# First pass of a two-layer graph kernel: some node differences on GpSimd, nodes of a quad in PSUM, statistics of six chunks on VectorE

### Which function is being tuned?

```python
h = relu(layernorm(x))
D = abs(h[:, :, None, :] - h[:, None, :, :])        # all pairs of nodes of a graph
p = einsum('bijc,oc->bijo', D, W1) + b1             # 64 outputs
p = (p - mean(p)) / sqrt(var(p) + EPS) * g1 + be1   # mean and variance over all pairs of all graphs
s = einsum('bijo,uo->biju', leaky(p), W2)[..., 0] + b2
A = softmax(where(adj > 0, s, NEG))
y = (A @ h) @ Wg.T + bg                             # then a batch norm, leaky, and
out = concat([h, leaky(bn(y))]) @ Wt.T + bt         # x = x + out
```

### What was edited?

The nodes of a quad are transposed a second time, into the PSUM bank (6 or 7 by turns) in which the node products stood, and from the second couple on VectorE takes one operand of its pairs from there and the other from `h_ext`. GpSimd makes the differences of chunks 1, 4 and 7 of each couple, both operands from SBUF. Chunks 1 and 4 are no longer made by maximum, so TensorE's form with node products is left for chunks 0, 3 and 6, and ScalarE takes the absolute value of five chunks. VectorE takes the statistics of chunks 1, 2, 3, 4, 6 and 7: of 2 and 7 from PSUM, of the others from the copy in SBUF that ScalarE makes, now without sum and square. Chunks 0 and 5 keep ScalarE's sum and square. The second pass still makes chunks 2 and 7 again, on VectorE from SBUF.

```diff
-MAXED = (0, 1, 3, 4, 6)
+MAXED = (0, 3, 6)
+POOLED = (1, 4, 7)
 PLAIN = (2, 7)
+COUNTED = (1, 2, 3, 4, 6, 7)
 KEPT = tuple(m for m in range(PER) if m not in PLAIN)
+TAKEN = tuple(m for m in range(PER) if m not in COUNTED)
+COPIED = tuple(m for m in COUNTED if m in KEPT)
+BY_DVE = tuple(m for m in range(PER) if m not in POOLED)
 LAG_COUNT = 3
+LAG_COPY = 5
-NORM_AT, TURN_AT, EXT_AT, NODE_AT, HIGH_AT, REST_AT, MID_AT, LOW_AT = 4, 5, 6, 7, 8, 13, 12, 18
+NORM_AT, TURN_AT, EXT_AT, NODE_AT, HIGH_AT, REST_AT, MID_AT, PLACE_AT, LOW_AT = 2, 3, 4, 5, 6, 10, 9, 11, 15
...
-        y_tile = psum[:, 7, 0:256]
+        def node_bank(u):
+
+            return psum[:, 6 + u % 2, :]
+
+        def y_tile(u):
+            return node_bank(u)[:, 0:256]
...
+        def own(c):
+            return h_ext[:, 2 * c:2 * c + 2, 0:N]
+
+        def subtract(engine, c, m, slot, op, nodes):
+
+            t = diff[slot].rearrange("p g (d i) -> p g d i", i=N)
+            steps = STEP
+            if m == PER - 1:
+                steps = STEP - 1
+                engine.memset(t[:, :, steps, N // 2:N], 0.0)
+                engine.tensor_tensor(t[:, :, steps, 0:N // 2], nodes[:, :, 0:N // 2],
+                                     h_ext[:, 2 * c:2 * c + 2, N // 2:N], op)
+            return engine.tensor_tensor(t[:, :, 0:steps, :], nodes.unsqueeze(2).broadcast_to([C, 2, steps, N]),
+                                        windows(h_ext[:, 2 * c, :], STEP * m + 1, [2, steps, N], [EXT, 1, 1]), op)
...
+            def differences(n):
+                if n >= SLOTS:
+                    pool.wait_ge(prod_ready, n - SLOTS + 1)
+                pool.wait_ge(h_ext_ready, n // QCH + 1)
+                c, m = divmod(n, PER)
+                subtract(nc.gpsimd, c, m, n % SLOTS, ALU.subtract, own(c)).then_inc(pool_diff, 1)
+
+            for n in range(CHUNKS):
+                if n in STAT_AT:
+                    deviation(STAT_AT.index(n))
+                if n % PER in POOLED:
+                    differences(n)
...
             def absolute(n):
-                act.wait_ge(diff_ready, n + 1)
+                if n % PER in POOLED:
+                    act.wait_ge(pool_diff, before(POOLED, n) + 1)
+                else:
+                    act.wait_ge(diff_ready, before(BY_DVE, n) + 1)
...
+                    last = (k - ZRING) // len(KEPT) * PER + KEPT[(k - ZRING) % len(KEPT)]
+                    if last % PER in COPIED:
+                        act.wait_ge(copies_counted, before(COPIED, last) + 1)
+                if n % PER in COUNTED:
+                    nc.scalar.copy(kept[k % ZRING], tile).then_inc(kept_ready, 1)
+                    return
+                t = before(TAKEN, n)
...
+            def transposes(u):
+                for b in range(QUAD):
+                    last = nc.tensor.transpose(node_bank(u)[:, N * b:N * b + N], h_nat[:, QUAD * u + b, :], ident[:, :])
+                return last
...
+            def place(u):
+                pe.wait_ge(y_rested, u + 1)
+                transposes(u).then_inc(placed, 1)
...
                 if n >= 3:
-                    if (n - 3) % PER in KEPT:
-                        pe.wait_ge(taken, before(KEPT, n - 3) + 1)
+                    if (n - 3) % PER in TAKEN:
+                        pe.wait_ge(taken, before(TAKEN, n - 3) + 1)
+                    elif (n - 3) % PER in KEPT:
+                        pe.wait_ge(kept_ready, before(KEPT, n - 3) + 1)
                     else:
                         pe.wait_ge(counted, before(PLAIN, n - 3) + 1)
...
-                subtract(c, m, slot, ALU.max if m in MAXED else ALU.subtract).then_inc(diff_ready, 1)
+                op = ALU.max if m in MAXED else ALU.subtract
+                if n < PER:
+                    subtract(nc.vector, c, m, slot, op, own(c)).then_inc(diff_ready, 1)
+                else:
+                    u = n // QCH
+                    dve.wait_ge(placed, u + 1)
+                    two = node_bank(u).rearrange("p (c g n) -> p c g n", c=2, n=N)[:, c % 2, :, :]
+                    subtract(nc.vector, c, m, slot, op, two).then_inc(diff_ready, 1)
 
             def count(n):
-                p = before(PLAIN, n)
-                dve.wait_ge(prod_ready, n + 1)
+                p = before(COUNTED, n)
+                if n % PER in KEPT:
+                    k = before(KEPT, n)
+                    dve.wait_ge(kept_ready, k + 1)
+                    src, done_with = kept[k % ZRING].rearrange("p (t x) -> p t x", t=2), copies_counted
+                else:
+                    dve.wait_ge(prod_ready, n + 1)
+                    src, done_with = prod[n % 3], counted
                 for t in range(2):
-                    last = nc.vector.bn_stats(plain_st[:, p, t, :], prod[n % 3][:, t, :])
-                last.then_inc(counted, 1)
+                    last = nc.vector.bn_stats(plain_st[:, p, t, :], src[:, t, :])
+                last.then_inc(done_with, 1)
...
-                if n < CHUNKS:
+                if n < CHUNKS and n % PER in BY_DVE:
                     differences(n)
...
-                m = n - LAG_COUNT
-                if m >= 0 and m % PER in PLAIN:
-                    count(m)
+                for lag, kinds in ((LAG_COUNT, PLAIN), (LAG_COPY, COPIED)):
+                    if 0 <= n - lag < CHUNKS and (n - lag) % PER in kinds:
+                        count(n - lag)
```

More of the change, by code:

```diff
@@ L51 @@
 NKEPT = COUPLES * len(KEPT)
+NCOUNTED = COUPLES * len(COUNTED)
 NPLAIN = COUPLES * len(PLAIN)
+NCOPIED = COUPLES * len(COPIED)
+NTAKEN = COUPLES * len(TAKEN)
 def before(kinds, n):
@@ L63 @@
 STAT_AT = (None, None, 60, 140)
-SCALE_AT = (None, 3, 64, 144)
-NORM_AT, TURN_AT, EXT_AT, NODE_AT, HIGH_AT, REST_AT, MID_AT, LOW_AT = 4, 5, 6, 7, 8, 13, 12, 18
+SCALE_AT = (None, 2, 64, 144)
+NORM_AT, TURN_AT, EXT_AT, NODE_AT, HIGH_AT, REST_AT, MID_AT, PLACE_AT, LOW_AT = 2, 3, 4, 5, 6, 10, 9, 11, 15
 DIFFED = tuple(m for m in range(PER) if m not in MAXED)
@@ L146, in two_layers @@
         y_rest = sb("y_rest", [128, 256])
-        sum_p = sb("sum_p", [128, NKEPT])
-        sum_m = sb("sum_m", [128, NKEPT])
-        plain_st = sb("plain_st", [128, NPLAIN, 2, 6])
+        sum_p = sb("sum_p", [128, NTAKEN])
+        sum_m = sb("sum_m", [128, NTAKEN])
+        plain_st = sb("plain_st", [128, NCOUNTED, 2, 6])
         st = sb("st", [128, 32])
@@ L171, in two_layers @@
             "y_mm", "y_high", "y_rested", "y_mid", "y_split"))
+        placed, pool_diff, copies_counted = sem("placed"), sem("pool_diff"), sem("copies_counted")
         diff_ready, abs_ready, prod_ready, taken, counted, kept_ready, shift_mm, shift_ready = (sem(n) for n in (
@@ L289, in _ @@
             sp.wait_ge(counted, NPLAIN)
+            sp.wait_ge(copies_counted, NCOPIED)
             sp.wait_ge(prod_ready, CHUNKS)
@@ L378, in _ @@
             nc.gpsimd.memset(last_mask[:, :], 1.0).then_inc(consts_set, 1)
-            own = minus_ident[:, 0:N].unsqueeze(1).broadcast_to([N, STEP, N])
+            first = minus_ident[:, 0:N].unsqueeze(1).broadcast_to([N, STEP, N])
             def pairs_of(k):
-                nc.gpsimd.tensor_tensor(pair_nodes[:, k, :].rearrange("p (d i) -> p d i", i=N), own,
+                nc.gpsimd.tensor_tensor(pair_nodes[:, k, :].rearrange("p (d i) -> p d i", i=N), first,
                                         windows(minus_ident[:, :], STEP * MAXED[k] + 1, [STEP, N], [1, 1]), ALU.add)\
@@ L399, in _ @@
                 pairs_of(k)
-            for g in range(2, len(GROUPS)):
-                deviation(g)
+            def differences(n):
[9 more added lines that the diff above has]
+                    differences(n)
             pool.wait_ge(stat_var, 1)
@@ L465, in turn_out @@
                 act.wait_ge(turned, u + 1)
-                whole = psum[:, 6, :].rearrange("p (b n) -> p b n", n=N)
+                whole = node_bank(u).rearrange("p (b n) -> p b n", n=N)
                 nc.scalar.copy(h_ext[:, QUAD * u:QUAD * u + QUAD, 0:N], whole)
@@ L471, in high @@
                 act.wait_ge(y_mm, u + 1)
-                nc.scalar.copy(y_part(u, 0), by_couple(y_tile)).then_inc(y_high, 1)
+                nc.scalar.copy(y_part(u, 0), by_couple(y_tile(u))).then_inc(y_high, 1)
             def middle(u):
@@ L502, in take @@
                     act.wait_ge(kept_stored[k % ZRING], k // ZRING * 16)
-                nc.scalar.activation(kept[k % ZRING], tile, ACT.Identity, accum_out=sum_p[:, k:k + 1])\
+                    last = (k - ZRING) // len(KEPT) * PER + KEPT[(k - ZRING) % len(KEPT)]
[5 more added lines that the diff above has]
+                t = before(TAKEN, n)
+                nc.scalar.activation(kept[k % ZRING], tile, ACT.Identity, accum_out=sum_p[:, t:t + 1])\
                   .then_inc(kept_ready, 1)
@@ L506, in take @@
                     act.wait_ge(shift_ready, 1)
-                nc.scalar.activation(tile, tile, ACT.Square, bias=sc(0), accum_out=sum_m[:, k:k + 1])\
```

(60 more changed lines are left out.)

### What did one profiled run look like?

One profiled execution on the slowest core, in us unless ns is written; L12 is line 12 of the kernel. 1 busy time (PEld: TensorE's weight loads), 2 busy tenths in 40 slices (PEclk: granted clock), 3 DMA queues, 4 the chain that ended last, 5 costly groups with the idle time before them and its releaser, 6 DMA issues.

```text
span 1249.0 us, 19022 instructions
## 1 busy us (share of the span) xinstructions
PE 1130.6 (91%) x7084; PEld 509.8 (41%) x7084; DVE 1106.7 (89%) x1317; ACT 1031.9 (83%) x1554; POOL 145.6 (12%) x92
## 2 busy tenths in 40 slices
PE   2999999999999999999999868899999999657886
PEld 1443443444344344434444311233333333337886
DVE  6999999999999999999999778799999999435777
ACT  3899998999998999999998859969898898116787
POOL 6000001000000000000000000111011111127541
PEclk9999999999999999999999979999999999759999
DMA  5333333333333333333333379999999999303232
GB/s 157 135 143 162 135 158 130 152 147 157 137 162 141 136 152 149 145 146 153 151 152 152 152 293 377 365 315 346 355 337 356 335 344 324 97 24 95 81 97 68
DMA packets 117611, 237.61 MB, mean 190 GB/s; under 512 B 17552, under 2 KB 65424, under 8 KB 117520
## 3 DMA queue, kind: packets, MB, share of 16 engines
q1 hardware_dynamic: 115936, 235.70, 51.6%
q10 hardware_dynamic: 1584, 0.69, 0.2%
HBM read 126.52 MB, written 109.84 MB: 189 GB/s over the span
## 4 chain that ended last, share of the span: by engine, by line
PE 59%; DVE 22%; ACT 7%; DMA 5%; issue 4%; POOL 3%; SPq 1%; ACTq 0%; DVEq 0%; POOLq 0%
PE psum L638 20%; PE psum L642 15%; PE psum L628 14%; DVE store L879 5%; ACT store L536 3%; DVE store L964 2%; DMA early<-score_rows 2%; DVE store L883 2%; PE psum L738 2%; PE psum L695 1%; POOL small L428 1%; PE psum L618 1%; ACT psum L507 1%; DVE ln_st L835 1%; ACT store L503 1%
## 5 line engine op out<-in xcount | busy, mean ns | idle before, releaser
L879 DVE TENSOR_TENSOR store<-h_ext 128x2048 f32<-128x2048 f32 x256 | 576.4, 2282 | 2.1 <-PE psum L628 2.0
L638 PE MATMUL psum<-store,w_twice 128*64 128x512 f32 x1280 | 330.9, 594 | 9.2 <-DVE early L859 6.6
L628 PE MATMUL psum<-store,w1tt_sb 128*64 128x512 f32 x1280 | 309.7, 605 | 20.5 <-DVE store L964 16.2
L642 PE MATMUL psum<-early 128*64 128x512 bf16 x1920 | 262.9, 380 | 0.0
L536 ACT ACTIVATE store<-store,st 128x1024 f32<-128x1024 f32 x192 | 226.4, 1241 | 8.9 <-DMA store<-kept_products 8.7
L503 ACT ACTIVATE store<-psum 128x1024 f32<-128x1024 f32 x192 | 199.2, 1038 | 33.0 <-PE psum L642 32.7
L507 ACT ACTIVATE psum<-psum,st 128x1024 f32<-128x1024 f32 x192 | 211.5, 1102 | 2.8 <-DVE st L914 2.8
L642 PEld LDWEIGHTS psum<-early 128*64 128x64 bf16 x1920 | 114.5, 110 | 221.7 <-issue 190.8
L495 ACT ACTIVATE store<-store 128x2048 f32<-128x2048 f32 x96 | 185.0, 1927 | 9.0 <-DVE store L879 9.0
L628 PEld LDWEIGHTS psum<-store,w1tt_sb 128*64 128x64 f32 x1280 | 84.4, 137 | 181.5 <-issue 133.2
L695 PE MATMUL psum<-store,w_rows 128*32 128x512 f32 x1024 | 131.9, 606 | 7.4 <-ACT store L536 7.4
(11 more groups left out here) (146 smaller groups left out, 1077.9 us busy)
## 6 DMA issues: line engine op xcount, KB each, us to landing
kept_products<-store SPq DMA_DIRECT2D x192, 512.0 KB, 2.6
store<-kept_products SPq DMA_DIRECT2D x192, 512.0 KB, 7.7
early<-score_skew SPq DMA_DIRECT2D x16, 384.0 KB, 6.8
early<-adj SPq DMA_DIRECT2D x16, 256.0 KB, 8.2
store<-x SPq DMA_DIRECT2D x16, 256.0 KB, 3.5
store<-adj_t SPq DMA_DIRECT2D x16, 256.0 KB, 3.1
out<-store SPq DMA_DIRECT2D x16, 256.0 KB, 2.4
score_rows<-early SPq DMA_DIRECT2D x64, 32.0 KB, 3.3
```

The costliest lines, as they stand in the source:

```text
L628: last = nc.tensor.matmul(t[MID * g:MID * g + MID, b, :], w1tt_sb[:, 0:MID], diff[slot][:, g, b * BANK:b * BANK + BANK], start=True, stop= ...
L638: nc.tensor.matmul(t[MID * g:MID * g + MID, b, :], w1_twice[:, :], diff[n % SLOTS][:, g, b * BANK:b * BANK + BANK], start=True, stop=False)
L642: last = nc.tensor.matmul(t[MID * g:MID * g + MID, b, :], y_parts[:, c, s, MID * g:MID * g + MID], pair_nodes[:, k, b * BANK:b * BANK + BANK],
L879: return nc.vector.tensor_tensor(t, both(c), shifted_both(c, m), op)
```

### How fast was the old version?

| | |
|---|---|
| time, median of 3 runs | 1248.95 us (1248.81 to 1249.01) |
| profiled execution, its own time | 1250.83 us |
| its span in the trace | 1249.0 us |
| busy over the span: PE, DVE, ACT, POOL | 91%, 89%, 83%, 12% |
| busy from 330 to 530 us, of 200: PE, DVE, ACT, POOL | 197.34, 193.42, 183.67, 5.50 us |
| granted TensorE clock in that stretch, of full speed | 1.00 |
| DMA share in that stretch | 0.36 |

### What happened to the run time?

The kernel now needs 2.5% less time.

The changed kernel takes 1217.11 us (median, 1213.99 to 1218.73) against 1248.88 us: a ratio of 0.9747 (95% interval 0.9724 to 0.9769), 31.8 us saved where 48 were forecast, inside the range. Its profiled execution has a span of 1216.9 us against 1249.0.

A forecast was written before the change was run, and what follows sets the result against it. VectorE was to bound the first pass: 20.6 - 6.8 + 5.5 = 19.3 us a couple, 19.8 with blocking and hand-overs. Saving 1.5 us a couple, 48 over 32, gave 1201 us, range 1181 to 1228.

The forecast's parts named there:

- VectorE's and GpSimd's prices: First pass: VectorE 2.28 us a difference and 0.69 a statistic; GpSimd near 5 us a difference, 15 for three.
- Exclusion between VectorE and GpSimd: Shared way to SBUF: VectorE's addition with both sources there took 1.68 us beside GpSimd's, against 0.69; PSUM operands avoid this.
- this case: First pass: differences exclude each other even so, 26.6 us a couple, kernel near 1420 us; chance of slower 0.09.
- The price of the low part: First pass: low parts of node products still made from SBUF twice, so about 0.5 us a couple added.
- What bounds the new rhythm: First pass: VectorE at 19.3 us a couple, 19.8 with SBUF blocking and imperfect hand-overs among three nearly level engines.
- its own sum for TensorE: First pass: 21.0 - 2.2 for two chunks made plain; with second transposes about 19.1 us a couple.
- ScalarE, put at 18.9: First pass: four squares and their sums dropped, two absolutes of 1.93 us added, about 18.9 us a couple.

### Why was the prediction right, and which of its steps were wrong?

The main cause of the gain is that a quad (four graphs), which took 42.3 us in the first pass, now takes 38.2 us in its steady stretches, and that TensorE sets this time: it is busy for 150.00 of 150 us there. In the kernel with both repairs that are told below, whose quads take 38.2 us as well, the quad fell to 37.1 us when a part of TensorE's products was left out (1182.75 us against 1196.77), and stayed at 38.2 when VectorE's statistics were cut short (1195.07). TensorE lost two of five products by maximum a couple (two graphs). The two halves of such a product start 1.50 us apart, so it takes 3.0 us, against some 1.7 for a plain one; four of them a quad are 5.2 us less, the second transposes are 0.6 more, and 4.1 us less were measured.

The prediction summed the work of each engine over a couple and gave 1201 us, in a range of 1181 to 1228; the kernel takes 1217.11. Point by point:

- **VectorE's and GpSimd's prices.** 2.28 us for a difference, 0.69 for a statistic and near 5 us for one of GpSimd were expected; they measured 2.27, 0.68 and 4.21. GpSimd was not short of time in the steady stretch: busy 98.5 of 150 us. The Trainium skill, "GPSIMD Engine Reference", section "Key points", puts VectorE at about twice GpSimd's speed for elementwise work; 4.21 against 2.27 us here is 1.85.
- **Exclusion between VectorE and GpSimd.** The prediction took from one pair of operations in the last stage that they exclude each other when both of VectorE's sources lie in SBUF, and that an operand in PSUM avoids it. Right for the pairs: with that operand read from SBUF again the kernel took 1401.89 us, where the changed one takes 1217.11 (the prediction had put this case near 1420), and differences of VectorE beside GpSimd stretched from 2.27 to 4.95 and 5.09 us. The Trainium skill, "SBUF — State Buffer", section "SBUF: two separate sides", describes the shared ports as an exclusive lock that the first comer keeps for its whole instruction; by that rule, the trace agrees, with 256 elements taking 3.98 us behind a difference of GpSimd and 0.40 us without one. Not every operation of GpSimd held VectorE up so, and there the rows decide. In the kernel before, the same addition of VectorE that took 1.68 us beside an addition of GpSimd kept its 0.69 beside a GpSimd operation with one source in SBUF that the profile shows running since 1.29 us earlier:

```profile
1166.68 1.93 POOL L435 TENSOR_SCALAR store<-store 128x512 f32<-128x512 int32 x1 [2.85 <-DVE soft L1079]
1167.97 0.69 DVE L1100 TENSOR_TENSOR store<-store 128x512 f32<-128x512 f32 x1
```

- **The price of the low part: wrong as an average.** The prediction added 0.5 us a couple throughout, for VectorE's one small operation that still has two SBUF sources (the low part of the node products, once a quad). It is all or nothing. In the second to fourth distance between quads, ahead of a stall that is told below, it took 2.88 us once and 3.98 twice, and the quad 40.5; in the steady stretches 0.40 and 38.2. With the operation given to GpSimd, the kernel took 1208.84 us and those early quads 38.2.
- **What bounds the new rhythm: wrong engine.** The forecast was VectorE's 19.3 us a couple, 19.8 with blocking and hand-overs. TensorE holds it at 19.1 (38.2 a quad), which the prediction had as its own sum for TensorE; VectorE without blocking needs about 18.6 (it was full at 37.1 us a quad). Operations of VectorE overlap at their ends, which made its sum too large: 199 statistics of 0.675 us fill 124.7 us, 0.63 each, so that eight add 5.0 us and not 5.5. ScalarE, put at 18.9, is busy 144.68 of 150 us, 18.4 a couple. The rhythm alone would have meant 0.7 us a couple more gain, 22 us over 32.
- **The step that was missing: the layer norm's chain.** Before the change GpSimd had nothing else to do in the first pass when it took the reciprocal root for two groups of quads. Now its differences stand behind that operation in program order, and it waited 14.15 us for VectorE's statistics, and 13.1 the second time; TensorE stood for 10.4 and 9.3 us. The two quads concerned took 51.0 and 49.3 us, against 46.1 each before the change: together 8 us lost, where 4.1 us less for each would have won 8.
- **The other missing term: the aggregate.** Three times as many statistics go into one aggregation that nothing overlaps: 10.54 us, before 3.61. That is 6.9 us of the end.

The sum, on the profiled executions: nine quads at 38.2 for 42.3 us, -36.9; three at 40.5, where they took 43.1, 42.3 and 42.3, -6.2; the two with a stall +8.1; the first quad, the ends and rounding -1.3; from the last product to the first matmul behind the aggregate +7.5 (14.4 against 6.9 us); all behind that -3.3. Together -32.1 us, which is 1216.9 against 1249.0. No cause is shown for the -3.3 us; among the seven kernels with the change, whose code is the same from there on, this part took 523.6 to 527.6 us, so it varies by some 4 us without a change of the code. That the total came out inside the range is in part luck, as the errors went both ways: a rhythm forecast too slow, against two stalls and an aggregate that the sum did not have.

Two moves repair most of this, and they depend on each other. Moving the statistics of VectorE eight chunks ahead removed the stalls and yet gave 1223.41 us, no gain over 1217.11: without the stall, the low part kept meeting a difference of GpSimd in every quad (40.5 us to the end). Giving the low part to GpSimd alone gave 1208.84 us, and both moves 1196.77 us. So the earlier statistics win 12 us once the low part is out of the way and nothing before, and the stall had been masking the blocking by shifting the engines against each other.

### What carries over to other kernels?

When work moves to an engine that was idle, look through that engine's program order for everything it already does: a small operation that waits for another engine was free before and now holds all that stands behind it. Give the moved work's partner no operation, however short, that shares its path to SBUF, since it can wait out a whole long one (here 0.40 us became 3.98), and a steady pipeline repeats the same meeting every period. Where a count of instructions grows, follow it to what gathers their results at the end (here 3.61 us became 10.54).

### What did the runs show of the hardware that I had not expected?

- A blocked VectorE operation is counted as busy: 3.98 us for 256 elements that take 0.40. An engine that was busy for 70.00 of 70 us still had 3.6 us of waiting in every quad; the mean of a group beside its shortest operation shows it (1.09 against 0.40 us).
- The time of the aggregation of statistics grows with its elements: 3.61 us for 768 and 10.54 us for 2304, 4.5 ns for each added one (6.93 us / 1536), from these two sizes.
- The same instructions ran at two stable rhythms, 40.5 and 38.2 us a quad, by whether one small operation of VectorE started about 0.5 us behind the start of GpSimd's difference or as much ahead of it.
- The exclusion depended on GpSimd's operation too: VectorE's addition with two sources in SBUF took 1.68 us beside an addition of GpSimd and 0.69 beside its operation with one source. No run varied only this.
